# Expert results scattered by token: a name column in the routed rows, indirect stores in the tile loop, plain loads of the picks, eight dense items in front and a lag of one

## The chip, the cores and the metric

One core of a Trainium2 chip. The time is that of the device in microseconds (us) for one execution; lower is better. Of several runs the median is given.

## What is computed

Eight images of three channels and 256 x 256 pixels are turned to grey and filtered for edges; each image is then a sequence of 256 tokens of width 256. An attention block with a window (16 heads) and a GELU layer of 1024 follow, and then the mixture of experts, which is where the change lies:

```python
def _L0_ffn_ref(x, gate_w, w1, w3, w2, sw1, sw3, sw2):
    N_EXPERTS = 16; TOP_K = 4
    xf = x.reshape(-1, dim)                                  # 2048 tokens of 256
    probs = jax.nn.softmax(xf @ gate_w.T, axis=-1)
    top_w, top_idx = jax.lax.top_k(probs, TOP_K)
    top_w = top_w / jnp.sum(top_w, axis=-1, keepdims=True)
    combine = jnp.zeros((T, N_EXPERTS)).at[rows, top_idx].set(top_w)
    act = jax.nn.silu(einsum(xf, w1)) * einsum(xf, w3)       # hidden width 128
    eout = jnp.einsum('teh,edh->ted', act, w2)
    moe_out = jnp.einsum('ted,te->td', eout, combine)
    shared = jax.nn.silu(xf @ sw1.T) * (xf @ sw3.T) @ sw2.T
    return (moe_out + shared).reshape(bsz, seq_len, dim)
```

The result of each layer is added to its input. All in float32; the matmuls are done in a high and a low part.

## The kernel before, in words

The kernel writes the streams of the five engines by hand: TensorE (`pe`), VectorE (`dve`), ScalarE (`act`), GpSimd (`pool`) and SyncE (`sp`, which only issues DMAs). Each stream is in order, and they meet through named semaphores.

*Stages.* Up to about 385 us the images go through grey, filter and attention; SyncE also fills a scratch tensor `xs` in HBM with zeros from the tile `pattern` (`prefill`, seven DMAs, each queued ahead of the load of a later image). Then the GELU layer runs for blocks of 512 tokens (b = 0 to 3), up to about 487 us.

*Routing.* The tokens of blocks 0 to 2 (ROUTED = 3, 12 token tiles of 128) are computed only at their four experts. `rows_norm(b)` on ScalarE writes a block's normalised rows to `XR` (two buffers); VectorE finds for each of four picks a slot in `xs`, where each expert has a region (`slots`, tile `index`); `scatter(b)` on GpSimd writes the rows there, 16 indirect DMAs for a block. `tile_table` makes a table of 64 tiles of 128 rows, each of one expert.

*Tile loop.* A step p of 32 (DUOS) treats two tiles: SyncE loads them from `xs` into `xt` (`load_tiles`, three buffers), TensorE turns them (`turn_tiles`), multiplies with the expert's weights (`tile_hidden`), turns the hidden part (`turn_hidden`), multiplies again (`tile_out`); ScalarE and VectorE split and combine in between (`tile_x`, `tile_rest`, `tile_gate`, `tile_product`, `tile_hidden_high`, `tile_hidden_low`); ScalarE copies the result to `tile_y` (`tile_result`, three buffers) and GpSimd stores it back to the rows of `xs` that it came from, at an address that it reads from the table.

*Picks.* After the last store GpSimd gathers the rows of the four picks of each token tile from `xs` into `got` (GOT = 4 buffers), four indirect DMAs for each of the 12 tiles; ScalarE scales them with the gates (`picks_scale`), VectorE adds them to `Hb` (`picks_add`), SyncE stores the result.

*Dense items.* The list DENSE has 20: the shared expert for the four blocks, and the 16 experts for block 3, whose tokens all go through all experts. The first BEFORE of them stand ahead of the tile loop, where the scatters are still under way, and the rest after it. There a tile of picks is scaled and added with each item from item BEFORE + LAG on. The hidden layer of an item needs two banks, and the next item's `dense_hidden` stands ahead of an item's `dense_out` on TensorE.

## Time and profile before

| | |
|---|---|
| median of 3 runs | 708.05 us (705.75 to 713.18) |
| profiled execution, its own time | 706.0 us |
| its span from the first to the last instruction | 703.7 us |
| TensorE, VectorE, ScalarE, GpSimd busy | 608.3, 478.6, 376.7, 338.8 us |
| granted TensorE clock, mean | 0.948 |

An engine's busy time counts its compute instructions; on GpSimd the issue of an indirect DMA is counted too. In the rows L12 is line 12 of the kernel, PE is TensorE, DVE VectorE, ACT ScalarE, POOL GpSimd and SPq the queue of DMAs of SyncE; "out<-in" are the names of the tiles, and what stands in brackets at the end is the idle time ahead of the instruction and what ended it. Times in a timeline count from the start of the span.

### The profile page before, as it was taken

How to read it: one execution, taken by the hardware profiler on the slowest of the kernel's cores; microseconds unless marked ns; L12 is line 12 of the kernel's file. 1: busy time of each engine (PE TensorE's matmuls, PEld its weight loads, DVE VectorE, ACT ScalarE, POOL GpSimd, SP SyncE). 2: the span in 40 equal slices, each digit the busy share in tenths (PEclk: the TensorE clock that was granted, in tenths of full speed). 3: DMA queues.
4: the chain of work that ended last, by engine and by line, in shares of the span. 5: the costliest groups of instructions: out<-in, count | busy, mean ns of one | idle time of the engine just before them, and what ended most of it. 6: DMA issues, size and time to landing. Idle time of an engine off the chain costs nothing.

```text
span 703.7 us, 13474 instructions
## 1 busy us (share of the span) xinstructions
PE 608.3 (86%) x3883; PEld 469.0 (67%) x3883; DVE 478.6 (68%) x1167; ACT 376.7 (54%) x1015; POOL 338.8 (48%) x316
## 2 busy tenths in 40 slices
PE   1478988989899898998997979889799999999892
PEld 0355665746657566575665968778579999987772
DVE  4446768679686896869874647575885555448885
ACT  3144545546455374554757567672555666544553
POOL 3471442715436263312364655747752333337773
PEclk9788999989999899899999999999999999999996
DMA  3310807135080440714001203415234555423443
GB/s 114 89 46 25 269 1 251 44 124 170 1 289 2 161 130 1 246 45 149 0 1 29 86 0 114 139 62 182 105 106 143 178 171 180 146 73 113 128 130 110
DMA packets 58925, 76.61 MB, mean 109 GB/s; under 512 B 7016, under 2 KB 50936, under 8 KB 58616
## 3 DMA queue, kind: packets, MB, share of 16 engines
q1 hardware_dynamic: 51192, 54.98, 25.0%
q0 software_dynamic: 7680, 20.98, 8.7%
q8 instruction: 26, 0.43, 0.2%
q14 instruction: 27, 0.22, 0.1%
HBM read 31.75 MB, written 44.04 MB: 108 GB/s over the span
## 4 chain that ended last, share of the span: by engine, by line
PE 42%; DVE 27%; ACT 11%; issue 10%; POOL 5%; DMA 3%; DVEq 0%; SPq 0%; ACTq 0%; POOLq 0%
PE bank L591 18%; PE bank L601 5%; POOL picked L577 5%; PE bank L635 4%; PE bank L699 4%; ACT prob L1051 3%; DVE root L1306 3%; PE bank L715 3%; DVE negmax L1393 2%; DVE root L1309 2%; PE bank L904 2%; PE bank L656 2%; DVE root L1311 2%; DVE pT L1399 2%; DMA picked<-xs,index 2%
## 5 line engine op out<-in xcount | busy, mean ns | idle before, releaser
L1051 ACT ACTIVATE prob<-bank,negmax 128x128 f32<-128x128 f32 (+1 forms) x256 | 105.0, 426 | 65.1 <-DVE negmax L1393 64.9
L699 PE MATMUL bank<-idf,prob 128*128 128x128 f32 x384 | 64.8, 293 | 14.7 <-ACT prob L1051 14.7
L1399 DVE COPY pT<-bank 128x512 f32<-128x512 f32 x96 | 65.5, 682 | 12.5 <-PE bank L699 12.5
L1393 DVE TENSOR_REDUCE negmax<-bank 128x2 f32<-128x512 f32 (+1 forms) x96 | 64.7, 680 | 3.8 <-PE bank L690 3.1
L570 POOL DMA_DIRECT2D xs<-tile_y x64 | 34.7, 541 | 67.2 <-issue 67.2
L553 POOL DMA_INDIRECT xs<-XR,index x48 | 48.4, 1009 | 30.1 <-DVE index L1587 16.4
L699 PEld LDWEIGHTS bank<-idf,prob 128*128 128x128 f32 x384 | 42.0, 144 | 28.6 <-ACT prob L1051 19.3
L450 POOL TENSOR_TENSOR qkr<-rcos,rsin 128x512 f32<-128x512 f32 x16 | 20.3, 1270 | 84.5 <-DVE rsin L1359 84.5
L690 PEld LDWEIGHTS bank<-QKT 64*128 64x128 f32 x256 | 35.4, 185 | 32.6 <-issue 32.6
L577 POOL DMA_INDIRECT picked<-xs,index x48 | 48.3, 1007 | 16.8 <-issue 15.0
L1051 ACT ACTIVATION_READ_ACCUMULATOR prob<-bank,negmax 128x1 f32 x256 | 54.0, 211 | 0.0
L690 PE MATMUL bank<-QKT 64*128 64x128 f32 (+1 forms) x256 | 53.1, 307 | 0.0
L591 PE MATMUL bank<-XT,W 128*128 128x512 f32 x160 | 53.1, 394 | 0.0
L601 PE MATMUL bank<-gray,bands 128*128 128x512 f32 x144 | 38.6, 414 | 15.6 <-DVE halo_band L1472 15.6
L591 PE MATMUL bank<-W,sh_high 128*128 128x256 f32 x160 | 33.2, 306 | 15.1 <-DVE sh_low L1662 15.0
L591 PE MATMUL bank<-W,Xhigh 128*128 x256 | 45.5, 300 | 0.4 <-issue 0.4
L601 PEld LDWEIGHTS bank<-gray,bands 128*128 128x128 f32 x144 | 27.2, 197 | 21.1 <-DVE halo_band L1472 15.6
L591 PE MATMUL bank<-w2high,G 128*128 128x256 f32 x128 | 38.2, 299 | 2.8 <-POOL Glow L533 2.8
L656 PE MATMUL bank<-idf,qks 128*128 128x128 f32 x256 | 36.8, 284 | 4.3 <-POOL qks L456 2.7
L591 PEld LDWEIGHTS bank<-W,sh_high 128*128 128x128 f32 x160 | 26.8, 204 | 20.2 <-DVE sh_low L1662 19.8
L456 POOL TENSOR_TENSOR qks<-qkr,qks 128x512 fp32r<-128x512 f32 x32 | 40.0, 1281 | 0.4 <-ACT qks L1024 0.3
L635 PE MATMUL bank<-wqk,hT 128*128 128x512 f32 x64 | 39.1, 766 | 1.2 <-ACT hT L1006 1.2
(206 smaller groups left out, 1657.6 us busy)
## 6 DMA issues: line engine op xcount, KB each, us to landing
xs<-pattern SPq DMA_DIRECT2D x6, 4224.0 KB, 14.7
xt<-xs SPq DMA_DIRECT2D x64, 128.0 KB, 2.2
xs<-tile_y POOLq DMA_DIRECT2D x64, 128.0 KB, 2.2
staged<-in_expertsT SPq DMA_DIRECT2D x17, 384.0 KB, 3.9
xin<-in_x SPq DMA_DIRECT2D x24, 256.0 KB, 7.1
result<-Hb SPq DMA_DIRECT2D x16, 128.0 KB, 2.0
xs<-pattern SPq DMA_DIRECT2D x1, 1280.0 KB, 11.2
w<-in_w1T SPq DMA_DIRECT2D x1, 1024.0 KB, 4.9
```

Source lines behind the costliest of these rows:

```text
L456: pool.tensor_tensor(qks[:, t, qk, :, low], qkr[:, t, qk].unsqueeze(2).broadcast_to([P, HEADS, 2, HD]), qks[:, t, qk, :, high].bitcast(F32 ...
L553: pool.indirect_dma_start(out=xs, out_offset=bass.IndirectOffsetOnAxis(ap=index[:, b, t, k:k + 1], axis=0), in_=XR[:, b % 2, t], in_offset ...
L577: pool.indirect_dma_start(out=got[t % GOT][:, k], out_offset=None, in_=xs, in_offset=bass.IndirectOffsetOnAxis(ap=index[:, t // BT, t % BT ...
L591: mm = pe.matmul(dst, left, right, start=(first and n == 0), stop=(last and n == len(steps) - 1))
L601: pe.matmul(Fb[f][:], bands[:, left, f, dx], gray[:, v, right, :, dx:dx + D], start=(dx == 0 and n == 0), stop=False)
L635: mm = pe.matmul(Fb[1 - t][:], hT[:, c, t * P:t * P + P], wqk[:, c], start=(c == 0), stop=(c == KC - 1))
L656: mm = pe.transpose(Fb[1 - half][:, j * P:j * P + P], qks[:, t, qk, heads].rearrange("p h a d -> p (h a d)").bitcast(F32), idf[:])
L690: mm = pe.matmul(S[k][:, slot * keys:slot * keys + keys], QKT[r, u, 0, pair, 0:P] if k == 0 else QKT[r, u, 0, pair, P:T], QKT[r, u, 1, pai ...
L699: mm = pe.transpose(TP[n % 2][:, q * P:q * P + P], prob[:, n % 2, q * P:q * P + P], idf[:])
L1051: a = act.activation(prob[:, n % 2, h * keys:h * keys + keys], S[k][:, h * keys:h * keys + keys], ACT.Exp, bias=negmax[:, u, n, h:h + 1], ...
L1393: dve.tensor_reduce(negmax[:, u, n, 0:heads], S[k][:].rearrange("p (h k) -> p h k", h=heads), AX.X, ALU.max, negate=True).then_inc(sem["ne ...
L1399: dve.tensor_copy(pT[:, n // 3 % 2, 4 * (n % 3):4 * (n % 3) + 4], TP[n % 2][:].rearrange("p (q k) -> p q k", q=4)).then_inc(sem["pT_copied ...
```

## The change

The rows of `XR`, `xt`, `pattern` and `xs` become one element longer (ROW = 257). The last element is a name: the row of a new tensor `ys` at which the result for this token and pick belongs. ScalarE writes the name of pick 0 ahead of the rows of a block; GpSimd scatters pick 0 of the four token tiles, then adds 1 to the name column of a tile and scatters its next pick, and so on; each addition waits until the scatter of that tile before it has landed. After blocks 0 and 1 GpSimd waits for all their scatters and signals `block_sent`, for which ScalarE's norm two blocks later waits.

In the tile loop VectorE takes the names out of each loaded tile (`tile_index`; rows that hold no token have the name 0 and get a row of their own in a spill part of `ys`), and GpSimd stores both results of a step with indirect DMAs to `ys`. The four picks of a token lie side by side there, so that SyncE loads those of a token tile with one plain DMA of 512 KB; the 48 gathers are gone. BEFORE goes from 6 to 8 and LAG from 3 to 1.

```diff
-BEFORE = 6
+BEFORE = 8
 GOT = 4
-LAG = 3
+LAG = 1
+ROW = D + 1
+SPILL = TILE_MAX * P
...
-            pattern = sb("pattern", [P, D], until=phase)
+            pattern = sb("pattern", [P, ROW], until=phase)
...
-        xt = sb("xt", [P, XTS, 2, D])
+        xt = sb("xt", [P, XTS, 2, ROW])
...
-        XR = sb("XR", [P, 2, BT, D])
+        XR = sb("XR", [P, 2, BT, ROW])
...
-        first = sb("first", [P, 3, EXPERTS])
+        first = sb("first", [P, 4, EXPERTS])
+        where = sb("where", [P, DUOS, 2], I32)
...
-                sp.dma_start(xs_tiles[:, at(j, count)], pattern[:].unsqueeze(1).broadcast_to([P, count, D])
+                sp.dma_start(xs_tiles[:, at(j, count)], pattern[:].unsqueeze(1).broadcast_to([P, count, ROW])
                              ).then_inc(sem["prefilled"], 16)
...
             def load_tiles(p):
                 w(sp, sem["turned"], p - XTS + 1)
+                w(sp, sem["where_ready"], p - XTS + 1)
                 for z in range(2):
                     sp.dma_start(xt[:, p % XTS, z], xs[bass.ds(row_of(2 * p + z), P), :]).then_inc(xt_loaded[p % XTS], 16)
 
             sp.wait_ge(sem["table_ready"], 1)
-            for b in range(ROUTED):
-                sp.wait_ge(scattered[b], 16 * BT * TOPK)
+            for t in range(BT):
+                sp.wait_ge(scattered[t], 16 * TOPK * ROUTED)
             for p in range(DUOS):
                 load_tiles(p)
-            for t in range(RTILES):
+
+            picks = ys[SPILL:SPILL + RTOK * TOPK].rearrange("(t p k) d -> p t k d", p=P, k=TOPK)
+
+            def load_picks(t):
+                w(sp, sem["picks_added"], t - GOT + 1)
+                sp.dma_start(got[t % GOT][:], picks[:, t]).then_inc(got_in[t % GOT], 16)
+
+            def store_out(t):
                 sp.wait_ge(sem["picks_added"], t + 1)
                 sp.dma_start(ov[:, t], Hb[:, t]).then_inc(sem["out_stored"], 16)
+
+            for n in range(YTS):
+                sp.wait_ge(y_stored[n], 32 * len(range(n, DUOS, YTS)))
+            for t in range(RTILES):
+                load_picks(t)
+                if t >= GOT:
+                    store_out(t - GOT)
+            for t in range(RTILES - GOT, RTILES):
+                store_out(t)
...
             def scatter(b):
                 pool.wait_ge(sem["slots_ready"], b + 1)
-                pool.wait_ge(sem["xf_ready"], BT * (b + 1))
-                for t in range(BT):
-                    for k in range(TOPK):
+                pool.wait_ge(sem["xf_ready"], (BT + 1) * (b + 1))
+                for k in range(TOPK):
+                    for t in range(BT):
+                        if k > 0:
+                            pool.wait_ge(scattered[t], 16 * (TOPK * b + k))
+                            name = XR[:, b % 2, t, D:ROW]
+                            pool.tensor_scalar(name, name, 1.0, None, ALU.add).then_inc(sem["renamed"], 1)
+                            pool.wait_ge(sem["renamed"], BT * ((TOPK - 1) * b + k - 1) + t + 1)
                         pool.indirect_dma_start(
                             out=xs, out_offset=bass.IndirectOffsetOnAxis(ap=index[:, b, t, k:k + 1], axis=0),
-                            in_=XR[:, b % 2, t], in_offset=None).then_inc(scattered[b], 16)
+                            in_=XR[:, b % 2, t], in_offset=None).then_inc(scattered[t], 16)
+                if b + 2 < NBLK:
+                    for t in range(BT):
+                        pool.wait_ge(scattered[t], 16 * TOPK * (b + 1))
+                    pool.sem_inc(sem["block_sent"], 1)
...
             for p in range(DUOS):
+                pool.wait_ge(sem["where_ready"], p + 1)
                 pool.wait_ge(sem["y_ready"], p + 1)
-                for z, stored in enumerate((y_stored, odd_stored)):
-                    i = WORDS + 2 * p + z
-                    row = pool.value_load(table[0:1, i:i + 1], min_val=0, max_val=SLOTS + (SPARE - 1) * P)
-                    pool.dma_start(xs[bass.ds(row, P), :], tile_y[:, p % YTS, z]).then_inc(stored[p % YTS], 16)
-            for n in range(YTS):
-                pool.wait_ge(y_stored[n], 16 * len(range(n, DUOS, YTS)))
-                pool.wait_ge(odd_stored[n], 16 * len(range(n, DUOS, YTS)))
-            for t in range(RTILES):
-                w(pool, sem["picks_added"], t - GOT + 1)
-                for k in range(TOPK):
+                for z in range(2):
                     pool.indirect_dma_start(
-                        out=got[t % GOT][:, k], out_offset=None, in_=xs,
-                        in_offset=bass.IndirectOffsetOnAxis(ap=index[:, t // BT, t % BT, k:k + 1], axis=0)
-                        ).then_inc(got_in[t % GOT], 16)
+                        out=ys, out_offset=bass.IndirectOffsetOnAxis(ap=where[:, p, z:z + 1], axis=0),
+                        in_=tile_y[:, p % YTS, z], in_offset=None).then_inc(y_stored[p % YTS], 16)
...
+            for n in range(4, BEFORE - 2):
+                dense_hidden(n)
+                dense_out(n - 1)
             dense_hidden(BEFORE - 2)
...
                 if b >= 2:
-                    act.wait_ge(scattered[b - 2], 16 * BT * TOPK)
+                    act.wait_ge(sem["block_sent"], b - 1)
+                if b < ROUTED:
+                    act.activation(XR[:, b % 2, :, D:ROW], first[:, 3, BT * b:BT * b + BT].unsqueeze(2), ACT.Identity
+                                   ).then_inc(sem["xf_ready"], 1)
...
+            def tile_index(p):
+                dve.wait_ge(xt_loaded[p % XTS], 32 * (p // XTS + 1))
+                dve.scalar_tensor_tensor(out=where[:, p], in0=first[:, 3, RTILES:RTILES + 2], scalar=float(2 * P * p),
+                                         in1=xt[:, p % XTS, :, D], op0=ALU.add, op1=ALU.max
+                                         ).then_inc(sem["where_ready"], 1)
...
             tile_rest(1)
+            tile_index(0)
+            tile_index(1)
             for p in range(DUOS):
                 tile_product(p)
                 if p + 2 < DUOS:
                     tile_rest(p + 2)
+                    tile_index(p + 2)
...
-    route = np.zeros((P, 3, EXPERTS), np.float32)
+    route = np.zeros((P, 4, EXPERTS), np.float32)
+    route[:, 3, 0:RTILES] = SPILL + TOPK * (P * np.arange(RTILES)[None, :] + tile[:, None])
+    route[:, 3, RTILES:RTILES + 2] = P * np.arange(2)[None, :] + tile[:, None]
...
-    xs = nc.dram_tensor("xs", (SLOTS + SPARE * P, D), F32).ap()
+    xs = nc.dram_tensor("xs", (SLOTS + SPARE * P, ROW), F32).ap()
+    ys = nc.dram_tensor("ys", (SPILL + RTOK * TOPK, D), F32).ap()
```

GpSimd's queue from the last weight subtraction ahead of the scatters on, before (`W` are the split weights, `XR` the rows):

```order
L545 TENSOR_TENSOR W<-staged,W 128x768 [waits w_high] x5
L553 DMA xs<-XR,index 26624x256 [waits xf_ready,slots_ready]
L553 DMA xs<-XR,index 26624x256 x15
L553 DMA xs<-XR,index 26624x256 [waits xf_ready,slots_ready]
L553 DMA xs<-XR,index 26624x256 x15
```

and now:

```order
L564 TENSOR_TENSOR W<-staged,W 128x768 [waits w_high] x5
L577 DMA xs<-XR,index 26624x257 [waits xf_ready,slots_ready]
L577 DMA xs<-XR,index 26624x257 x3
L575 TENSOR_SCALAR XR<-XR 128x1 [waits scattered0]
L577 DMA xs<-XR,index 26624x257 [waits renamed]
L575 TENSOR_SCALAR XR<-XR 128x1 [waits scattered1]
L577 DMA xs<-XR,index 26624x257 [waits renamed]
L575 TENSOR_SCALAR XR<-XR 128x1 [waits scattered2]
L577 DMA xs<-XR,index 26624x257 [waits renamed]
```

Between the scatters of picks 1 to 3 stand 12 additions to the name column for each block, and the tiles alternate.

GpSimd's queue where the tile loop begins, before (`table` is the table of tiles):

```order
L545 TENSOR_TENSOR W<-staged,W 128x768 [waits w_high] x5
L569 TENSOR_LOAD table [waits y_ready]
L569 ISA x2
L570 ISA
L570 DMA xs<-tile_y 128x256
L569 TENSOR_LOAD table
```

and now:

```order
L564 TENSOR_TENSOR W<-staged,W 128x768 [waits w_high] x5
L597 DMA ys<-tile_y,where 14336x256 [waits y_ready,where_ready]
L597 DMA ys<-tile_y,where 14336x256
L597 DMA ys<-tile_y,where 14336x256 [waits y_ready,where_ready]
L597 DMA ys<-tile_y,where 14336x256
```

A store has lost its read of the table and its register work, and has become indirect.

ScalarE's queue where the first picks are scaled, before (`sh_silu` and `sh_high` are steps of a dense item, `tile_y` the result of the last tiles):

```order
L1204 ACTIVATE sh_silu<-bank0 128x512 [waits sh_prod,sh_h_done]
L1232 ACTIVATE tile_y<-bank5 128x512 [waits odd_stored1,y_stored1,y_done]
L1209 ACTIVATE sh_high<-sh_hid 128x512 [waits sh_out_done,sh_prod]
L1204 ACTIVATE sh_silu<-bank1 128x512 [waits sh_prod,sh_h_done]
L1209 ACTIVATE sh_high<-sh_hid 128x512 [waits sh_out_done,sh_prod]
L1204 ACTIVATE sh_silu<-bank0 128x512 [waits sh_prod,sh_h_done]
L1209 ACTIVATE sh_high<-sh_hid 128x512 [waits sh_out_done,sh_prod]
L1204 ACTIVATE sh_silu<-bank1 128x512 [waits sh_prod,sh_h_done]
L1209 ACTIVATE sh_high<-sh_hid 128x512 [waits sh_out_done,sh_prod]
L1273 ACTIVATE picked0<-picked0,gates 128x256 [waits got0,gates_ready]
L1273 ACTIVATE picked0<-picked0,gates 128x256 x3
```

and now:

```order
L1229 ACTIVATE sh_silu<-bank0 128x512 [waits sh_prod,sh_h_done]
L1256 ACTIVATE tile_y<-bank5 128x512 [waits y_stored1,y_done]
L1234 ACTIVATE sh_high<-sh_hid 128x512 [waits sh_out_done,sh_prod]
L1229 ACTIVATE sh_silu<-bank1 128x512 [waits sh_prod,sh_h_done]
L1234 ACTIVATE sh_high<-sh_hid 128x512 [waits sh_out_done,sh_prod]
L1300 ACTIVATE picked0<-picked0,gates 128x256 [waits got0,gates_ready]
L1300 ACTIVATE picked0<-picked0,gates 128x256 x3
L1229 ACTIVATE sh_silu<-bank0 128x512 [waits sh_prod,sh_h_done]
L1234 ACTIVATE sh_high<-sh_hid 128x512 [waits sh_out_done,sh_prod]
```

The scaling of the first picks stood behind the fourth item of the tail and now stands behind the second; the `sh_silu` of the item after it is queued behind the scaling in both.

## Rows read from the trace of the kernel before

**Rows 1.** GpSimd's timeline in the tail: last store, first and last gather.

```profile
628.56 0.54 POOL L570 DMA_DIRECT2D xs<-tile_y  x1 [0.60 <-issue]
631.57 1.20 POOL L577 DMA_INDIRECT picked<-xs,index  x1 [2.47 <-issue]
...
693.00 1.21 POOL L577 DMA_INDIRECT picked<-xs,index  x1 [0.30 <-issue]
```

**Rows 2.** VectorE's timeline in the tail: start us, us, what, idle before it.

```profile
625.54 0.69 DVE L1657 TENSOR_TENSOR sh_hid<-sh_silu,bank 128x512 f32<-128x512 f32 x1 [2.55 <-ACT sh_silu L1204]
...
629.00 0.69 DVE L1657 TENSOR_TENSOR sh_hid<-sh_silu,bank 128x512 f32<-128x512 f32 x1 [1.38 <-ACT sh_silu L1204]
...
633.18 0.69 DVE L1657 TENSOR_TENSOR sh_hid<-sh_silu,bank 128x512 f32<-128x512 f32 x1 [1.32 <-ACT sh_silu L1204]
...
663.90 0.68 DVE L1657 TENSOR_TENSOR sh_hid<-sh_silu,bank 128x512 f32<-128x512 f32 x1
...
668.40 0.68 DVE L1657 TENSOR_TENSOR sh_hid<-sh_silu,bank 128x512 f32<-128x512 f32 x1
...
689.73 0.68 DVE L1657 TENSOR_TENSOR sh_hid<-sh_silu,bank 128x512 f32<-128x512 f32 x1
...
697.99 0.69 DVE L1686 TENSOR_TENSOR picked<-picked 128x512 f32<-128x512 f32 x1 [1.51 <-ACT picked L1273]
```

**Rows 3.** Windows, columns in the first row.

```profile
core 0: us, PE busy (x) PEld busy (x) DVE busy (x) ACT busy (x) POOL busy (x), PEclk, DMA share, GB/s
497.60:500.40 2.80, 2.74 (x13) 2.74 (x14) 2.39 (x17) 0.00 (x0) 2.19 (x3) 0.50 0.28 102
...
530.00:620.00 90.00, 89.78 (x709) 84.80 (x709) 45.50 (x89) 54.82 (x119) 31.42 (x58) 1.00 0.51 161
```

**Rows 4.** TensorE's timeline in the front: the turn of the first tile.

```profile
520.53 0.60 PE L904 MATMUL bank<-idf,xt 128*128 128x128 f32 x4
```

**Rows 5.** SyncE's timeline, 425 to 705 us: the loads of tiles.

```profile
512.68 95.45 SPq L407 DMA_DIRECT2D xt<-xs  x64
```

**Rows 6.** GpSimd's scatters: last of block 0 and 1, first and last of 2.

```profile
459.50 0.96 POOL L553 DMA_INDIRECT xs<-XR,index  x1 [0.30 <-issue]
...
487.97 0.96 POOL L553 DMA_INDIRECT xs<-XR,index  x1 [0.30 <-issue]
489.84 0.96 POOL L553 DMA_INDIRECT xs<-XR,index  x1 [0.91 <-DVE index L1587]
...
509.20 0.96 POOL L553 DMA_INDIRECT xs<-XR,index  x1 [0.30 <-issue]
```

**Rows 7.** GpSimd's groups by form: the smallest tensor operation.

```profile
L539 POOL TENSOR_TENSOR gatelow<-gate,gatehigh 128x32 fp32r<-128x32 f32 x1 | 0.3, 259 | 0.0
```

**Rows 8.** ScalarE's timeline: the norm of block 2.

```profile
466.64 2.06 ACT L1152 ACTIVATE XR<-Hb,bias,root 128x256 f32<-128x256 f32 x4
```

**Rows 9.** DMA view: KB each, us to landing.

```profile
xs<-pattern SPq DMA_DIRECT2D x6, 4224.0 KB, 14.7
...
wqk<-in_wqkT SPq DMA_DIRECT2D x1, 512.0 KB, 3.7
```

**Rows 10.** Page, part 5: busy us, mean ns, idle before.

```profile
L570 POOL DMA_DIRECT2D xs<-tile_y x64 | 34.7, 541 | 67.2 <-issue 67.2
L553 POOL DMA_INDIRECT xs<-XR,index x48 | 48.4, 1009 | 30.1 <-DVE index L1587 16.4
```

**Rows 11.** VectorE's timeline in the tile loop.

```profile
540.79 0.42 DVE L1707 TENSOR_TENSOR tile_low<-bank,tile_high 128x256 fp32r<-128x256 f32 x1 [0.29 <-ACT tile_high L1226]
```

**Rows 12.** ScalarE's timeline: last tile result, scaling of the last picks.

```profile
625.62 0.60 ACT L1232 ACTIVATE tile_y<-bank 128x512 f32<-128x512 f32 x1
...
696.25 1.70 ACT L1273 ACTIVATE picked<-picked,gates 128x256 f32<-128x256 f32 x4 [3.58 <-DMA picked<-xs,index]
```

**Rows 13.** GpSimd's timeline in the picture stage: the third image.

```profile
87.16 4.51 POOL L436 TENSOR_SCALAR xin<-xin 128x512 f32<-128x512 f32 x3 [3.42 <-DMA xin<-in_x]
...
103.16 1.18 POOL L444 TENSOR_TENSOR gray<-xin,gray 128x512 fp32r<-128x512 f32 x1 [7.51 <-ACT gray L1000]
```

More of the change, by code:

```diff
@@ L84 @@
 xfT_done xfT_copied xfT_low gate_high gate_low gateT_done gateT_copied gate_done gate_max gate_shift gate_exp top_ready keys_set replaced picked
-sum_ready combine_ready masked ranked slot_part counted slots_ready gates_ready scattered0 scattered1 scattered2
+sum_ready combine_ready masked ranked slot_part counted slots_ready gates_ready scattered0 scattered1 scattered2 scattered3
 tile_part tile_turned table_ready
-ffn_loaded staged0 staged1 staged2 staged3 staged4 w_high w_low w_mid w_late pattern_set ones16_set prefilled
+ffn_loaded staged0 staged1 staged2 staged3 staged4 w_high w_low w_mid w_late  ones16_set prefilled
 sh_h_done sh_silu sh_prod sh_high sh_low sh_out_done sh_acc
 xt_loaded0 xt_loaded1 xt_loaded2 turned x_high x_low h_done silu_done hid_ready hT_done hid_high hid_low y_done y_ready
-y_stored0 y_stored1 y_stored2 odd_stored0 odd_stored1 odd_stored2 got0 got1 got2 got3 picks_scaled pick_part picks_added out_stored
+y_stored0 y_stored1 y_stored2 where_ready renamed block_sent got0 got1 got2 got3 picks_scaled pick_part picks_added out_stored
 """.split()
@@ L95, in build @@
           wqkT, wvT, woT, ls1_rows, n1w, n1b, n2w, n2b, w1T, b1, w2T, b2_rows, ls2_rows,
-          gateT, expertsT, before_me, route, word_places, xs, out):
+          gateT, expertsT, before_me, route, word_places, xs, ys, out):
     with ExitStack() as ctx:
@@ L180, in build @@
             halo_band = sb("halo_band", [HALO, 2, 2, NT, P], F32R, phase)
-            sb("between", [P, 3142 - 512 - 2560], until=phase)
+            sb("between", [P, 3142 - 512 - 2560 - 1], until=phase)
             x1 = sb("x1", [P, 2, NT, D], until=phase)
@@ L282, in build @@
         y_stored = tuple(sem[f"y_stored{n}"] for n in range(YTS))
-        odd_stored = tuple(sem[f"odd_stored{n}"] for n in range(YTS))
         got_in = tuple(sem[f"got{n}"] for n in range(GOT))
@@ L290, in build @@
         CREDIT_HIDDEN, CREDIT_LOW = GELUS, 1
-        scattered = tuple(sem[f"scattered{b}"] for b in range(ROUTED))
+        scattered = tuple(sem[f"scattered{t}"] for t in range(BT))
         ranks = bank[7][:, P:P + (BT + 1) * EXPERTS].rearrange("p (k e) -> p k e", e=EXPERTS)
@@ L494, in step @@
                     h2_low(i - 1)
-            pool.memset(pattern[:], 0.0).then_inc(sem["pattern_set"], 1)
+            pool.memset(pattern[:], 0.0).then_inc(sem["memset_done"], 1)
             pool.memset(ones16[:], 1.0).then_inc(sem["ones16_set"], 1)
@@ L814, in turn_experts_input @@
                 for half in range(2):
-                    pe.wait_ge(sem["xf_ready"], NT * (2 * b + half + 1))
-                    turn(turn_bank[half], XR[:, b % 2, 2 * half:2 * half + 2]).then_inc(sem["xfT_done"], 1)
+                    pe.wait_ge(sem["xf_ready"], NT * (2 * b + half + 1) + min(b + 1, ROUTED))
+                    turn(turn_bank[half], XR[:, b % 2, 2 * half:2 * half + 2, 0:D]).then_inc(sem["xfT_done"], 1)
             def gate_product(b):
@@ L1253, in _ @@
             gate_exp(last)
+            for n in range(4, BEFORE - 2):
+                dense_silu(n)
+                dense_high(n)
+            weights_high(15)
             dense_silu(BEFORE - 2)
             dense_high(BEFORE - 2)
-            weights_high(15)
             dense_silu(BEFORE - 1)
@@ L1270, in picks_scale @@
                 act.wait_ge(sem["gates_ready"], 3 * (t // BT + 1))
[L1271 removed]
+                act.wait_ge(got_in[t % GOT], 16 * (t // GOT + 1))
                 for k in range(TOPK):
@@ L1750, in _ @@
             dense_low(3)
-            dense_product(BEFORE - 2)
-            dense_add(BEFORE - 3)
-            dense_low(BEFORE - 2)
-            combine(last)
+            for n in range(4, BEFORE - 1):
+                dense_product(n)
+                dense_add(n - 1)
+                dense_low(n)
+                if n == 4:
+                    combine(last)
             dense_product(BEFORE - 1)
@@ L1845 @@
     result = nc.dram_tensor("result", (NIMG, T, D), F32, kind="ExternalOutput").ap()
-    xs = nc.dram_tensor("xs", (SLOTS + SPARE * P, D), F32).ap()
-    build(nc, xs=xs, out=result, **aps)
+    xs = nc.dram_tensor("xs", (SLOTS + SPARE * P, ROW), F32).ap()
+    ys = nc.dram_tensor("ys", (SPILL + RTOK * TOPK, D), F32).ap()
+    build(nc, xs=xs, ys=ys, out=result, **aps)
     r = run_bass_kernel_spmd(nc, [{f"in_{k}": v for k, v in arrays.items()}], core_ids=[0])
```

10 lines of the change are left out of this document (4 added, 6 removed).

## The prediction

> **What bounds the kernel now.** I read the timelines of the last 220 us first, then the windows, then the waits. The reader is to see three stretches. Call the shared item of four blocks and the sixteen expert items of the last block n = 0 to 19; each is a `dense_hidden`, `dense_silu`, `dense_product`, `dense_high`, `dense_low`, `dense_out`, `dense_add`.
>
> The tail (items 6 to 19, from 625.5 us on) is paced by the gathers. GpSimd issues 48 of them, the first at 631.57 and the last at 693.00, with 0.30 us ahead of each: (693.00 - 631.57) / 47 = 1.31 us for one, 5.2 us for the four of a token tile [rows 1]. While no picks are added an item takes 633.18 - 629.00 = 4.18 us, TensorE's own pace; where the picks lie ready it takes 668.40 - 663.90 = 4.50 us, which is what VectorE has to do for an item and a tile of picks: it waits for nobody in between. But from item 8 on the products average (689.73 - 633.18) / 11 = 5.14 us [rows 2]. The last picks wait for the last gather: VectorE idles 1.51 us for them and the span ends 5.7 us after that wait [rows 2].
>
> The tile loop (32 steps, about 526 to 625 us) is TensorE's: 89.78 us busy of 90 [rows 3]. A step takes about 3.05 us.
>
> The front (items 0 to 5) covers the scatters. TensorE turns the first tile at 520.53 directly behind an item [rows 4]; SyncE asked for it at 512.68 [rows 5], so that load has some 5 us of cover.
>
> **Scatters with a name column.** 36 of the 48 scatters now follow a `tensor_scalar` of 128x1 and a wait for it; the wait for the scatter four places earlier costs nothing (it was issued 5 us before; one lands 512.68 - 510.16 = 2.5 us after its instruction ends [rows 5, 6]). Price x of a rename: below, 0.1 us; the smallest tensor operation here, 32 times as long, takes 0.26 us [rows 7]. I take x = 0.3 (0.2 for the operation, 0.1 for its semaphore), with 0.1 and 0.8 as ends, the upper one because a rename can stand behind VectorE's port use. What it moves:
> - Block 0's last scatter ends at 460.46; now 12 x 0.3 = 3.6 later, and ScalarE's norm of block 2 waits for its landing through `block_sent`: 460.46 + 3.6 + 2.5 = 466.6, against 466.64 where the norm starts [rows 6, 8]. Cost 0, with no cover left.
> - Block 1 ends at 488.93 + 3.6, and GpSimd now waits 2.5 us for the landing: 495.0 in place of the 489.84 at which block 2 began. Block 2 needs 510.16 - 489.84 = 20.3 us and 3.6 more: 518.9, landed 521.4, which is 8.7 us later than before [rows 5, 6].
> - Queued behind block 2 on GpSimd are the five late weight subtractions; each has two items more time. Behind the wait on SyncE are the tile loads. The first tile was turned at 520.53 and now comes two items later, about 528.9; a tile asked for at 521.5 is in by 525.2 even at the 3.7 us of a load four times its size [rows 4, 9]. Cost 0, cover 3.7 us.
>
> **Two items moved to the front.** 2 x 4.18 = 8.4 us ahead of the tile loop [rows 2]. Hardly less: TensorE has only short gaps there. Weight slots 1 to 4 that items 4 to 7 use are split long before. T, the product with which the tail begins, moves from 625.54 to 633.9.
>
> **Tile loop.** GpSimd loses per step two table reads and two direct stores of 0.54 us and gets two indirect ones; the nearest row is the scatter, 1.01 us and 0.30 between: 2.6 us of a 3.05 us step [rows 6, 10]. Nobody waits for it: ScalarE reuses a buffer three steps (9 us) later. `tile_index`, 128x2, is 32 instructions on VectorE of some 0.15 us; VectorE waits 0.29 us for ScalarE at that place in each step [rows 11]. SyncE's reload of a tile buffer waits for it too, some 1.7 us later than for the turn, of 9 us. I take 0; ends 0 and 0.3 us a step.
>
> **Rows of 1028 bytes.** The seven fills of the scratch tensor, the scatters and the tile loads write or read rows off the 1024 grid. A fill lands in 14.7 us [rows 9]; no row here shows an odd pitch. I take no cost; rival below.
>
> **The tail.** Counted from T, which I set to 0:
> - the last tile result is copied at 0.1 to 0.7 [rows 12]; GpSimd starts 0.3 later, two issues of 0.96 with 0.30 between: 3.2; landing 2.5: 5.7.
> - SyncE loads the first four picks as one piece of 512 KB. The row of that size and shape lands in 3.7 us [rows 9]: 9.4. Ends: 2.0 us, which is what the last gather took to its user (696.25 - 694.21 [rows 1, 12]), and 6.
> - ScalarE scales, VectorE adds: before, from 696.25 to 699.6, 3.4 us [rows 2, 12]: 12.8. **Behind that, with lag 1, stands the product of item 10.** Without the wait it would be at 3.5 + 4.2 = 7.7; the short lag costs 5.1 us.
> - in that wait TensorE runs dry for some 5 us. After its idle 4.26 us before 497.66 the granted clock was 0.50 for 2.8 us (1.2 in place of 2.4 GHz) [rows 3]. Half of 2.8 us, 1.4, of which the 0.3 us of slack in each later item takes back a part: 0.7.
> - nine items to the product of item 19 at VectorE's 4.50 (four loads are in flight, each has 18 us): 40.5.
> - from there to the end of the span it was 703.7 - 689.73 = 14.0, less the 1.5 us wait for the last gather: 12.5 [rows 2].
>
> Sum: 633.9 + 12.8 + 0.7 + 40.5 + 12.5 = **700.4**, against the span of 703.7: -3.3 us. The items after the first picks win (5.14 - 4.50) on nine or ten of them, 6 us, the end wins 1.5, the two items that are no longer in the tail win 2 x 5.14, and the front takes 8.4 and the short lag 5.1 back. On the profiled execution's 706.0 that is 702.7; on the median of the runs, 708.05, it is 704.7. I give 703.5, between them.
>
> **Rivals.**
> *The front is half free and the first load quick.* TensorE's few waits in the front are filled by the new items (up to 1.6 us) and the load lands in 2 us in place of 3.7: 3.3 us more, 700. For it: 8.4 is an upper price. Against: items 4 and 5 stand there already at TensorE's pace. Chance 0.20.
>
> *Renames hold the chain up (slower than before).* It decides from x = 0.3 at the norm of block 2 and from about 0.45 at the first tile. At x = 0.8 the norm is late by 460.46 + 9.6 + 2.5 - 466.64 = 5.9 us, and everything with it. Block 1, whose slots are known at 467.5, starts at 472.6, 4.9 late, and is landed at 488.9 + 4.9 + 9.6 + 2.5 = 505.9; block 2 then ends at 535.8 and the first tile is in at 542, against a turn wanted at 534.8: 7 us more. 703.5 + 13 = 716. For it: GpSimd's scatters do not all take 0.96 us, their mean is 1.01 [rows 10], so something stretches them. Against: even the operation with 32 columns is 0.26 us. Chance 0.13.
> The Trainium skill, "SBUF — State Buffer", section "Who interferes with whom", says that a VectorE instruction with both inputs in SBUF and a GpSimd instruction that reads SBUF share a port pair, and that the later one waits for the whole of the earlier. The `Glow` and `sh_low` subtractions are of that kind, so by this page some renames would wait up to 0.7 us each. If every fourth did for half of that, an estimate from the page, x would be 0.4 and the sum 1.2 us larger; the row with the mean of 1.01 us neither shows nor excludes it.
>
> *The odd pitch slows the fills.* In the picture stage the next image's load is queued behind a fill; GpSimd waited 3.42 us for it at 87.16 and had 7.51 us to spare afterwards [rows 13]. It decides from a fill of about 22 us; at twice 14.7 the third image is 7.2 us late and each of the next ones a little: 712 to 716. Nothing in the trace speaks for it but that no such row occurs. Chance 0.10.
>
> *The indirect stores bound the tile loop.* From 3.05 / 2 = 1.52 us for one store. At 1.7 us: 32 x 0.35 = 11 us, 714. The single scatters and gathers stay at 0.96 to 1.4 us. Chance 0.07.
>
> **The numbers.** Forecast 0.50, quick front and load 0.20, the three slow ones 0.30 together. The range reaches from the quick case with a little more, 697, to 714, which leaves out the worst of the slow cases and, with both ends, some 0.15 to 0.2. About 1% (7 us) is what a measurement of this kernel can tell from no change. Faster by over 1% is most of the quick case and the lucky end of the forecast: 0.22. Slower by over 1% is most of the slow cases: 0.22. Within 1%: 0.56.
>
> **What would show it.** In the new profile: GpSimd's renames at about 0.2 us and the scatters 1.55 us apart; block 2 landed near 521; TensorE turning the first tile near 529 with no wait for a DMA; GpSimd's indirect stores 3.05 us a pair; the first load of picks landed some 9.4 us after T; one VectorE wait of about 5 us for `picked`, then items at 4.50 us with none. I am wrong if the scatters are over 1.7 us apart, if a fill takes over 22 us, if steps of the loop grow over 3.1 us, or if the items stay above 4.7 us after the first load: then VectorE is not what paces them.

## The result, and the profile after

The changed kernel takes 710.52 us in the median against 706.90 us for the kernel before (20 runs each): a ratio of 1.0073, with a 95% interval of 1.0047 to 1.0098. The ratio is taken from the fast executions of each kernel alone, so it is not the quotient of the two medians. The forecast was 703.5, half a per cent faster; it came out 0.7% slower, so it moved the other way, though within the 1% that I had given 0.56. Measured once more beside some of the experiments it took 709.76 us, with a ratio of 1.0017 whose interval (0.9966 to 1.0067) takes in no change.

The profiled execution has a span of 712.0 us. Part of that is chance: block 0's first scatter stands at 442.18 us, 439.79 before, while the kernels below, which share the code up to there, have it between 433.69 and 442.18. So I count from that scatter to the end: 269.8 us against 263.9, +5.9, and +5.0 in a second profile of the changed kernel. The forecast, counted so, was -3.3.

The tail first, as in [rows 2]: VectorE's timeline of the changed kernel.

```profile
644.97 0.69 DVE L1684 TENSOR_TENSOR sh_hid<-sh_silu,bank 128x512 f32<-128x512 f32 x1 [2.56 <-ACT sh_silu L1229]
648.44 0.69 DVE L1684 TENSOR_TENSOR sh_hid<-sh_silu,bank 128x512 f32<-128x512 f32 x1 [1.39 <-ACT sh_silu L1229]
656.22 0.69 DVE L1713 TENSOR_TENSOR picked<-picked 128x512 f32<-128x512 f32 x1 [4.92 <-ACT picked L1300]
657.74 0.68 DVE L1684 TENSOR_TENSOR sh_hid<-sh_silu,bank 128x512 f32<-128x512 f32 x1
...
673.17 0.68 DVE L1684 TENSOR_TENSOR sh_hid<-sh_silu,bank 128x512 f32<-128x512 f32 x1
...
700.21 0.68 DVE L1684 TENSOR_TENSOR sh_hid<-sh_silu,bank 128x512 f32<-128x512 f32 x1
```

The tail as a whole does what was forecast. From T (644.97) to the product of item 10 it is 12.77 us (12.8 said), behind one wait of 4.92 us (5.1 said); from 673.17 on six items take (700.21 - 673.17) / 6 = 4.51 us each (4.50 said); from T to the end of the span it is 67.0 us (66.5 said), 78.2 before. The three items from 657.74 to 673.17 take 15.4 us in place of 13.5, though; that comes back under "Tail" below.

The front doesn't. Four timelines of the changed kernel follow, one for each engine: GpSimd, SyncE's queue, VectorE, TensorE.

```profile
442.18 1.20 POOL L577 DMA_INDIRECT xs<-XR,index  x1 [8.18 <-DVE index L1614]
466.44 1.06 POOL L577 DMA_INDIRECT xs<-XR,index  x1 [0.28 <-POOL XR L575]
...
500.29 0.96 POOL L577 DMA_INDIRECT xs<-XR,index  x1 [2.72 <-DMA xs<-XR,index]
...
524.13 0.23 POOL L575 TENSOR_SCALAR XR<-XR 128x1 f32<-128x1 f32 x1
524.63 1.06 POOL L577 DMA_INDIRECT xs<-XR,index  x1 [0.28 <-POOL XR L575]
525.73 7.09 POOL L564 TENSOR_TENSOR W<-staged,W 128x768 fp32r<-128x768 f32 x4
```

```profile
529.97 26.20 SPq L410 DMA_DIRECT2D xt<-xs  x15
```

```profile
525.40 7.97 DVE L1689 TENSOR_TENSOR sh_low<-sh_hid,sh_high 128x512 fp32r<-128x512 f32 x1
533.48 0.69 DVE L1684 TENSOR_TENSOR sh_hid<-sh_silu,bank 128x512 f32<-128x512 f32 x1
```

```profile
525.89 0.62 PE L610 MATMUL bank<-XT,W 128*128 128x512 f32 x2
533.43 0.80 PE L610 MATMUL bank<-W,sh_high 128*128 128x256 f32 x2 [6.92 <-DVE sh_low L1689]
...
539.32 0.60 PE L923 MATMUL bank<-idf,xt 128*128 128x128 f32 x4
```

One VectorE instruction, the `sh_low` of a dense item, lasts 7.97 us. It is the same operation on the same tile as nineteen others, which take 0.68. Below I call such a stretched instruction a stand. This one ends 0.55 us after a row of four weight subtractions of GpSimd (525.73 + 7.09 = 532.82). TensorE waits 6.92 us for it, and starts again at half its clock:

```profile
core 0: us, PE busy (x) PEld busy (x) DVE busy (x) ACT busy (x) POOL busy (x), PEclk, DMA share, GB/s
526.00:533.40 7.40, 0.51 (x3) 0.09 (x1) 7.37 (x1) 0.60 (x1) 6.81 (x4) 0.78 0.22 62
533.40:536.80 3.40, 3.37 (x14) 3.28 (x15) 1.97 (x5) 0.34 (x1) 0.00 (x0) 0.50 0.39 115
```

In these windows of the changed kernel the granted clock is 0.50 for 3.4 us after the stand (1.2 in place of 2.4 GHz), with TensorE busy throughout: about 1.7 us of its work lost. When the first tile is turned at 539.32 no wait for its load is shown; the stand had covered it.

The kernel before had the same two operations beside each other, in rows that I had passed over: GpSimd, then VectorE.

```profile
510.18 5.45 POOL L545 TENSOR_TENSOR W<-staged,W 128x768 fp32r<-128x768 f32 x3
```

```profile
514.70 1.49 DVE L1662 TENSOR_TENSOR sh_low<-sh_hid,sh_high 128x512 fp32r<-128x512 f32 x1
```

There the row of three began at 510.18 and had 0.9 us left when `sh_low` came; it lasted 0.8 us longer than the others of its kind. The scatters with renames end 13 us later (counted from the first one), and the row now starts right beside a `sh_low`.

### The profile page after: what moved, and what is told of

Its sections match the earlier page's. It is cut to its first block, busy times and chain, and to the rows that moved or that the text cites. A ratio compares the mean times of both kernels' runs of the same rounds, so it can differ in the third digit from the quotient of the medians.

```text
span 712.0 us, 13250 instructions
## 1 busy us (share of the span) xinstructions
PE 613.6 (86%) x3883; PEld 473.2 (66%) x3883; DVE 484.8 (68%) x1199; ACT 376.4 (53%) x1018; POOL 332.4 (47%) x304
## 4 chain that ended last, share of the span: by engine, by line
PE 42%; DVE 28%; ACT 12%; issue 10%; POOL 4%; DMA 2%; DVEq 1%; SPq 0%; ACTq 0%; POOLq 0%
PE bank L610 17%; PE bank L620 5%; PE bank L654 4%; PE bank L718 4%; PE bank L734 3%; DVE root L1333 3%; ACT prob L1073 3%; DVE negmax L1420 2%; POOL xs L577 2%; DVE root L1336 2%; ACT picked L1300 2%; PE bank L675 2%; PE bank L923 2%; DVE root L1338 2%; DVE pT L1426 2%
## 5 line engine op out<-in xcount | busy, mean ns | idle before, releaser
L1073 ACT ACTIVATE prob<-bank,negmax 128x128 f32<-128x128 f32 (+1 forms) x256 | 105.0, 426 | 65.1 <-DVE negmax L1420 65.0
L597 POOL DMA_INDIRECT ys<-tile_y,where x64 | 61.9, 968 | 42.0 <-DVE where L1721 28.7
L577 POOL DMA_INDIRECT xs<-XR,index x48 | 51.9, 1082 | 26.9 <-POOL XR L575 10.0
L610 PE MATMUL bank<-XT,W 128*128 128x512 f32 x160 | 54.7, 404 | 0.0
L455 POOL TENSOR_SCALAR xin<-xin 128x512 f32<-128x512 f32 x21 | 31.3, 1504 | 17.8 <-DMA xin<-in_x 17.1
```

Of the source, the lines that this page charges most:

```text
L577: pool.indirect_dma_start(out=xs, out_offset=bass.IndirectOffsetOnAxis(ap=index[:, b, t, k:k + 1], axis=0), in_=XR[:, b % 2, t], in_offset ...
L597: pool.indirect_dma_start(out=ys, out_offset=bass.IndirectOffsetOnAxis(ap=where[:, p, z:z + 1], axis=0), in_=tile_y[:, p % YTS, z], in_off ...
L610: mm = pe.matmul(dst, left, right, start=(first and n == 0), stop=(last and n == len(steps) - 1))
L1073: a = act.activation(prob[:, n % 2, h * keys:h * keys + keys], S[k][:, h * keys:h * keys + keys], ACT.Exp, bias=negmax[:, u, n, h:h + 1], ...
```

## The experiments

The kernel before had medians of 706.1 to 708.0 beside them. The ratio is against the kernel before, run on the same chip, with its 95% interval. The changed kernel did not run beside gap, lag2, defer, no_names, three8, front6, ahead6, odd_fill and drained, so differences to it are given against both of its medians, 710.52 and 709.76. The last three columns count in the profiled execution from block 0's first scatter: the turn of the first tile, T (the product with which the tail begins), the end of the span.

| kernel | median, us | ratio | turn | T | end |
|---|---|---|---|---|---|
| before | 706.90 | 1 | 80.7 | 185.8 | 263.9 |
| changed | 710.52 | 1.0073 (1.0047 to 1.0098) | 97.1 | 202.8 | 269.8 |
| changed, again | 709.76 | 1.0017 (0.9966 to 1.0067) | 96.4 | 202.1 | 268.9 |
| gap | 704.34 | 0.9981 (0.9943 to 1.0019) | 90.7 | 197.6 | 264.3 |
| drained | 704.16 | 0.9973 (0.9935 to 1.0011) | 92.0 | 198.0 | 264.1 |
| lag2 | 706.31 | 1.0010 (0.9988 to 1.0032) | 98.7 | 204.3 | 266.2 |
| gap_lag | 698.90 | 0.9899 (0.9861 to 0.9938) | 89.2 | 196.5 | 259.0 |
| defer | 708.83 | 1.0075 (1.0037 to 1.0112) | 96.4 | 201.9 | 268.0 |
| no_names | 709.85 | 1.0050 (1.0024 to 1.0077) | 96.8 | 202.3 | 268.9 |
| three8 | 694.72 | 0.9868 (0.9789 to 0.9947) | 87.6 | 194.5 | 256.9 |
| three8, again | 699.57 | 0.9935 (0.9899 to 0.9972) | 89.1 | 195.9 | 258.4 |
| front6 | 704.31 | 0.9971 (0.9934 to 1.0008) | 87.6 | 194.9 | 261.3 |
| ahead6 | 704.16 | 0.9972 (0.9929 to 1.0015) | 90.0 | 198.6 | 264.7 |
| b8 | 715.88 | 1.0170 (1.0097 to 1.0243) | 89.1 | 193.5 | 272.0 |
| odd_fill | 705.97 | 0.9970 (0.9932 to 1.0009) | 81.5 | 186.5 | 265.3 |

### gap: GpSimd lets VectorE go first

```diff
             for k in range(MID_LOW, EXPERTS + 1):
+                pool.wait_ge(sem["sh_low"], min(k - MID_LOW + BEFORE - 2, BEFORE))
                 weights_low(k, "w_late")
```

> The changed kernel, in which GpSimd waits for a sh_low of VectorE (the fifth item's, the next two items', then no more) ahead of each late weight subtraction, in place of running four of them in a row at 525.73 us. Theory 1 (the shared port): in the changed kernel VectorE's sh_low at 525.40 lasted 7.97 us against 0.68 because it stood against this run of four; with gaps every sh_low of the front is at 0.7 to 1 us, TensorE's wait of 6.9 us for it goes, the first tile (asked for at 530) becomes what is late next by 1 to 2 us, and the time falls by 5 to 7 us against the changed kernel: 704 to 706. Theory 2 (the late first tile is what costs): TensorE only waits at another place, the first tile is turned at 538 to 539.3 as now, and the time stays within 1.5 us of the changed kernel.

704.34, which is 6.2 and 5.4 us less than the changed kernel's two medians; in the profile the end comes 5.5 and 4.6 us earlier. GpSimd and VectorE of this kernel:

```profile
524.91 1.83 POOL L564 TENSOR_TENSOR W<-staged,W 128x768 fp32r<-128x768 f32 x1 [0.46 <-DVE sh_low L1690]
528.86 1.82 POOL L564 TENSOR_TENSOR W<-staged,W 128x768 fp32r<-128x768 f32 x1 [2.12 <-DVE sh_low L1690]
```

```profile
524.14 0.68 DVE L1690 TENSOR_TENSOR sh_low<-sh_hid,sh_high 128x512 fp32r<-128x512 f32 x1
...
528.11 0.68 DVE L1690 TENSOR_TENSOR sh_low<-sh_hid,sh_high 128x512 fp32r<-128x512 f32 x1
```

The stand and TensorE's wait for it are gone, and as theory 1 said the first tile is late next, by 1.2 us. The same two engines, the same instructions, only the order in time differs. The last three subtractions are still a row, from 534.19 on, and now stand beside the first steps of the tile loop: TensorE waits there 0.81 us for a `tile_hid` and 1.35 us for the load of a tile.

### drained: the same row, separated

The stand could be one instruction waiting for one instruction, or for the whole row. Here each subtraction waits for the one before it, and for nothing of VectorE:

```diff
             for k in range(MID_LOW, EXPERTS + 1):
+                if k > MID_LOW:
+                    pool.wait_ge(sem["w_late"], k - MID_LOW)
                 weights_low(k, "w_late")
```

> The changed kernel, in which each late weight subtraction of GpSimd after the first waits for the one before it to be finished (its own semaphore, no wait for VectorE). The four still stand one behind the other at 525 us. Theory 1 (VectorE is shut out because the next subtraction is issued before the last has ended): a gap of 0.1 to 0.3 us opens between two subtractions, sh_low gets in at the first of them, lasts 2 us or less in place of 6.4 to 8, and the time falls by 4 to 6 us, to that with the gaps that wait for VectorE. Theory 2 (GpSimd wins each time it asks, however short the gap): sh_low stands the whole run of four again, 7 us or more, and the time is that of the changed kernel or up to 1 us more.

GpSimd, then VectorE:

```profile
523.22 8.25 POOL L564 TENSOR_TENSOR W<-staged,W 128x768 fp32r<-128x768 f32 x4
```

```profile
522.89 2.72 DVE L1691 TENSOR_TENSOR sh_low<-sh_hid,sh_high 128x512 fp32r<-128x512 f32 x1
...
528.25 1.54 DVE L1691 TENSOR_TENSOR sh_low<-sh_hid,sh_high 128x512 fp32r<-128x512 f32 x1
```

`sh_low` began 0.3 us ahead of the row as in the changed kernel, and ended some 0.6 us after the first subtraction (523.22 and about 1.83 us). That is a little more than the 2 us of theory 1. The row takes 8.25 in place of 7.09 us, which is the price of the gaps, and the time is that of gap. So the length of the stand comes from issuing the row back to back.

### lag2 and gap_lag: the short lag

`LAG = 2` in place of 1, alone and together with the edit of gap.

> The changed kernel with a lag of 2 in place of 1: the first picks are added one item later, and two tiles of picks are left behind the last item in place of one. Theory 1 (the wait behind the short lag costs what the trace shows, 5.1 us, and a leftover pick costs 2.6 us): VectorE's product of item 11 comes 4.5 us earlier counted from the product of item 8, the end 2.6 us later; in all 2 to 3 us less than the changed kernel. Theory 2 (the tail is bound by what TensorE and VectorE have to do, and the wait only moves): within 1 us of the changed kernel.

> The changed kernel with two of the three edits, the gaps ahead of GpSimd's late subtractions and the lag of 2; block 2 waits for the landing of block 1 as in the changed kernel. Theory 1 (the first tile is what is late next, so the earlier scatters were worth 2 to 3 us once the gaps are there): 2 to 3 us more than with all three edits, some 702. Theory 2 (the earlier scatters are worth nothing): the time of all three.

lag2 takes 4.2 and 3.5 us less than the changed kernel's two medians. Its tail from T is 266.2 - 204.3 = 61.9 us against 67.0: the wait for the first picks is 0.57 us in place of 4.92, the granted clock stays at 1.00 behind it (0.50 for 6 us in the changed kernel), and the leftover tile of picks costs 1.5 us, not 2.6. Its front is a little worse (T at 204.3), with a `sh_low` of 7.97 us as before. gap_lag gives both: 698.90, 1% faster than the kernel before. Theory 1 of gap_lag, that the earlier scatters would be worth 2 to 3 us more, is not borne out: three8, measured on the same chip, took 699.57 us, and in its two profiles the end comes 2.1 and 0.6 us earlier (256.9 and 258.4 against 259.0). gap_lag still has a stand. Its last three subtractions run beside `tile_index`, the instruction that the change itself adds on VectorE; GpSimd, then VectorE:

```profile
530.87 5.41 POOL L564 TENSOR_TENSOR W<-staged,W 128x768 fp32r<-128x768 f32 x3 [2.19 <-DVE sh_low L1690]
```

```profile
532.87 3.42 DVE L1722 SCALAR_TENSOR_TENSOR where<-first,xt 128x2 int32<-128x2 f32 x2
```

TensorE waits 2.52 us for the `tile_hid` that VectorE makes next.

### defer: block 2 does not wait for block 1

```diff
+                        if k == 0 and b == 2:
+                            pool.wait_ge(scattered[t], 16 * TOPK * b)
+                            if t == BT - 1:
+                                pool.sem_inc(sem["block_sent"], 1)
...
-                if b + 2 < NBLK:
+                if b == 0:
```

> The changed kernel, in which GpSimd does not wait for the landing of block 1 before it starts on block 2: each scatter of block 2 waits only for the one four places earlier, and block_sent is raised at the fourth. Theory 1 (this wait of 2.7 us is in the chain to the first tile): block 2 starts 2.4 us earlier and the first tile is asked for at about 527.5; as the late subtractions start 2.4 us earlier too, they meet another sh_low, or the same one for a longer time (up to 7 us), and the time stays within 2 us of the changed kernel. Theory 2 (the late first tile sets the front): 2.4 us less.

SyncE asks for the first tile 84.0 us after the first scatter (87.8 in the changed kernel), yet the turn stays at 96.4. The row of three now meets another VectorE instruction, a copy of 16 columns, and TensorE waits 5.51 us for the `sh_low` behind it. GpSimd, then VectorE:

```profile
517.92 5.40 POOL L564 TENSOR_TENSOR W<-staged,W 128x768 fp32r<-128x768 f32 x3
```

```profile
517.30 6.06 DVE L1585 COPY keys<-top 128x16 f32<-128x16 f32 x1
```

### no_names: without the renames

> The changed kernel without the 36 renames and the waits for them. Left out: the names; expert results are stored in tile order and the picks are read from there, so that every transfer keeps its size and number. Prices the renames. Theory 1 (renames cost 0.34 us each plus stretched ones): scatters stand 1.26 us apart, a block of 16 takes 20.5 us in place of 25.3, block 2 is landed near 516, the first tile is asked for some 13 us earlier, and the four subtractions of GpSimd move to about 512; what that gives in time depends on whether a sh_low stands against them: 3 to 8 us less than the changed kernel. Theory 2 (the front is bound elsewhere, by the two items): within 1.5 us of the changed kernel.

The scatters take 20.5 to 23.3 us a block and the first tile is asked for at 78.9 in place of 87.8. Of these 9 us nothing arrives at the end: 268.9. The row of three stands against `sh_low` at 512.41 us, which lasts 6.12 us, and TensorE waits 4.99 us for it. Theory 1 missed the size. Theory 2 had it, but not for its reason: a stand as large as before is there. The renames delay the scatters, but what costs is what the row behind the scatters meets.

### three8, ahead6 and front6: how many items in front

three8 is gap, lag2 and defer together, with eight items. front6 is the changed kernel with six items and a lag of 2. ahead6 is three8 with six items, and each rename issued one scatter ahead of the one that needs it:

```diff
+                        n = BT * k + t + 1
+                        if BT <= n < BT * TOPK:
+                            rename(n // BT, n % BT)
```

> Three edits of the changed kernel together: gaps ahead of GpSimd's late subtractions, block 2 not waiting for the landing of block 1, a lag of 2. Eight items in front. Theory 1 (the port stand, the late first tile and the short lag are separate costs): the gaps give 5 to 6 us, the lag 3, and the earlier scatters the 2.7 us that TensorE still waits for tiles with gaps alone: 9 to 11 us less than the changed kernel, 699 to 701 against a kernel before of 706. Theory 2 (they share their time): the gain of the gaps alone, 704.

> The kernel with the three edits and eight items in front once more, with more rounds, because the first time gave a wide interval. From its trace, counted from the first scatter of block 0 to the end: 256.9 us against 263.9 in the kernel before, 7.0 us less; the rest of the 11 us between the medians would be chance. Theory 1: 698 to 700 against 706 for the kernel before (a ratio of 0.989 to 0.992). Theory 2 (the whole 11 us are real): 0.985 or less.

> The changed kernel with six items in front as before the change, and a lag of 2 so that all twelve tiles of picks are added beside items 8 to 19. Theory 1 (the front cost 17 us for two items because one sh_low stood 7.3 us against GpSimd's run): the first tile, asked for at the same time after the scatters, is turned with a wait of some 8 us of TensorE for its load, no sh_low stands against the four subtractions, the product with which the tail begins comes 6 to 9 us earlier than in the changed kernel, the tail takes 67 us from there: 5 to 8 us less than the changed kernel. Theory 2 (two more items are needed as cover for the scatters): TensorE's wait for the first tile takes back all of the 8.4 us and the longer tail adds: the time of the changed kernel or up to 3 us more.

> The three edits with six items in front, and each rename issued one scatter ahead of the one that needs it. Theory 1: a scatter with its rename takes 1.5 us in place of 1.6, block 2 is landed some 76.5 us after the first scatter of block 0 (87.8 in the changed kernel), the first tile is turned 81 to 83 us after it as in the kernel before, the tail takes 67 us: 8 to 11 us less than the kernel before, 695 to 698. Theory 2 (the scatters with renames are too slow for six items): TensorE waits 4 us or more for the first tile, and the time is that with eight items or more, 700 to 704.

The first median of three8 (694.72) rests on four runs, and its profile has an early first scatter; twelve runs give 699.57, as theory 1 of the second expectation had it; the ratio, 0.9935, is a little nearer to 1 than it said.

front6 came out as theory 1 said: TensorE waits 7.58 us for the first tile, no `sh_low` stands, T is at 194.9. It takes 6.2 and 5.4 us less than the changed kernel, although it lacks the cover; part of that is the lag, and against lag2, which has the same lag, it is 2.0 us, or 4.9 in the profiles. The row of four does hold VectorE up here too, but at another instruction. GpSimd, then VectorE:

```profile
520.71 7.08 POOL L564 TENSOR_TENSOR W<-staged,W 128x768 fp32r<-128x768 f32 x4
```

```profile
520.39 7.49 DVE L1591 SCALAR_TENSOR_TENSOR pick<-repl,gexp 128x64 f32<-128x64 f32 x1
```

TensorE waits for its load in that time, so the profile shows no wait of TensorE for this stand.

ahead6 fell: block 2 needs 23.8 us in place of 25.4, but in block 1 a rename waited 4.56 us for a landing, so that block took 30.3 us, and TensorE waited 8.95 us for the first tile.

### b8: eight items in front of the kernel before

> The kernel before with eight items in front in place of six, and nothing else: picks are still gathered one by one, with a lag of 3. Theory 1 (the tail of the kernel before is paced by GpSimd's 48 gathers, which start when the tile loop ends): the two items take 8.4 us in front and give nothing back, VectorE waits longer for picks: 7 to 9 us more than the kernel before. Theory 2 (the items fill waits in front, or the tail shortens by their work): within 3 us of the kernel before.

The forecast priced the two items at 8.4 us: here the turn moves by 89.1 - 80.7 = 8.4 and T by 7.7. The tail is no shorter, because it waits for gathers; the last three additions of picks on VectorE:

```profile
695.36 0.69 DVE L1692 TENSOR_TENSOR picked<-picked 128x512 f32<-128x512 f32 x1 [1.47 <-ACT picked L1279]
700.48 0.69 DVE L1692 TENSOR_TENSOR picked<-picked 128x512 f32<-128x512 f32 x1 [3.51 <-ACT picked L1279]
705.74 0.69 DVE L1692 TENSOR_TENSOR picked<-picked 128x512 f32<-128x512 f32 x1 [3.65 <-ACT picked L1279]
```

Without the plain loads the eight items cost 8.1 us in the profile, and 9.0 us between the medians. With them, and with the gaps, they give something: gap_lag ends at 259.0, front6 with six items and the same lag at 261.3, though front6 lacks the gaps.

### odd_fill and the changed kernel again

odd_fill is the kernel before, with rows of 1028 bytes in the seven fills alone.

> The kernel before, in which only the seven fills write rows of 1028 bytes; every scatter, store, load and gather stays at 1024. Theory 1 (the odd rows made the fills of the changed kernel slower, 19.0 us in place of 14.7, with no one waiting for them): a fill lands in 19 us here too, the loads of images in 9 in place of 7, and the time is that of the kernel before within 1 us. Theory 2 (they cost the 2 us by which the changed kernel's picture stage was late in its profile): 1.5 to 2.5 us more than the kernel before.

> The changed kernel itself beside the others on the same chip. Expected: 3 to 4 us more than the kernel before, sh_low at 7.97 us against the run of four subtractions again, and a first scatter of block 0 that starts anywhere between 434 and 442 us after the span's start, since the kernels that share this code up to there did; theory 2, that the picture stage of the changed kernel is slower by its odd rows, has it at 442 again.

A fill lands in 17.1 us in place of 14.7 (19.0 and 17.7 in the two profiles of the changed kernel), and nobody waits for it: 705.97 against 706.12. The changed kernel's second profile has the first scatter at 439.18. The fills cost nothing here, and the 2.4 us at the start of its first profile are chance. Its `sh_low` lasted 6.43 us this time: it came 1.3 us after the row had begun, and ended 0.55 us after the row again.

## Why the prediction was wrong, point by point

- **Scatters with a name column.** The failed step is its last, which put the subtractions and the first tile at "Cost 0": "Queued behind block 2 on GpSimd are the five late weight subtractions; each has two items more time." They do have the time; what I did not ask is what they do to VectorE while they run. They held a `sh_low` for 7.97 us, and TensorE waited for it. The forecast had the turn at 528.9 - 439.8 = 89.1 us after the first scatter; it is 97.1. TensorE's wait of 6.92 us and the 1.7 us lost at the low clock are 8.6, and without the stand (gap) the turn comes 6.4 us earlier, where it then waits 1.2 us for its load. The price x was 0.3; undisturbed, two scatters with a rename stand 1.60 us apart in place of 1.26, so x is 0.34; eight of the 36 renames took 0.37 to 1.03 us in place of 0.23, and with these and stretched scatters a block grew by 4.6 to 5.6 us, 0.39 to 0.47 for each of twelve. The tile was asked for at 87.8 in place of 81.6: 4.4 us of it the scatters, 1.8 the last landing, 4.3 us in place of 2.5. That is 6.2 us, over the cover of 3.7: the cover, too, was mis-sized. Behind the stand it was not felt, but it is part of the reason why taking the stand away is not enough. Counted from the first scatter the forecast's end was 260.6, the changed kernel's is 269.8, and that of gap is 264.3: of these last 3.7 us 1.6 lie ahead of the turn and 1.9 in the tile loop.
- **Two items in front.** 8.4 us was right (b8).
- **Tile loop.** 0 was right within 0.6 us: from the turn to T it is 105.7 us against 105.0. It does not hold once the gaps push GpSimd's last row into the loop: 106.9 us in gap and 107.3 in gap_lag, where TensorE waits behind `tile_index`. A store takes 0.97 us.
- **Odd pitch.** Right on the time; the fill grew by 16 to 29% all the same.
- **Tail.** Its sum was right within 0.5 us, and its first term within 0.03. Two others missed and largely cancelled. The low clock behind the wait was put at 0.7 us: TensorE, idle for 4.50 us, ran at a granted clock of 0.50 from 660.6 to 666.6, 6.0 us and not 2.8, and the three items up to 673.17 took 1.9 us more than 3 x 4.50. The end was put at 12.5 and took 712.0 - 700.21 = 11.8. That the sum fits so well is in part luck.
- **Rivals.** "Renames hold the chain up" had its condition half fulfilled (x near 0.45) and gave 716, by a chain in which the blocks of scatters hold each other up; the time went up as it said, but less, and through the stand; no_names shows that shorter scatters give nothing back while the row behind them makes a stand. The indirect stores and the fills did not decide.
- **The page.** The Trainium skill, "SBUF — State Buffer", section "Who interferes with whom", stood in the forecast as a price for GpSimd's renames, as if only GpSimd could be the later one. It says that whoever issues first holds the pair and the other blocks. For the renames the trace agrees: beside two weight subtractions of VectorE (449.70 to 451.51) a rename lasted 1.03 us, to 451.59. But VectorE can be the other, and here its instruction is one that TensorE waits for. The traces agree that operations with two inputs in SBUF and copies are the victims (`sh_low`, `pick`, `where`, `keys<-top`). They do not agree that it is blocked only for the other's instruction: every `sh_low`, the `pick` and the copy lasted to the end of the back-to-back row that they met, in the kernel before too, and drained shows that a gap between two instructions ends it. Nor can the order be read from the records: the `sh_low` of the changed kernel begins 0.33 us ahead of the row, that of its second profile 1.26 us after the row had begun, and both are held.

What stays open: in gap, three8 and ahead6 a VectorE operation of two columns got in between the second and the third subtraction of a row (two of them took 1.71 us together), in gap_lag it stood to the end (3.42). What decides at such a boundary, no run shows. Nor is it settled why the tiles were asked for 2.6 to 3.3 us after the last scatter in some profiles of the kernels with names, and 4.3 to 4.5 in others (changed, changed again, drained).

## What to carry to other kernels

When an edit moves a run of GpSimd work in time, look not only at who waits for it but at which VectorE instructions with two inputs in SBUF, and which copies, will stand beside it (those that the edit adds, too), and whether TensorE waits for one of them; an unusual maximum beside a low median of one form in the trace (7.97 beside 0.68 us, or 1.49 in the kernel before) is the sign. Break such a run with a wait, even for its own previous instruction. Only then tune how much work stands in front: the change was worth 1% after all (gap_lag, 698.9 us), with one wait in a loop and a lag of 2.

## What the hardware showed that I had not expected

- A row of GpSimd subtractions issued back to back can hold a VectorE instruction with two inputs in SBUF, or a copy, to the end of the row: 7.97, 7.97, 7.49 and 6.43 us beside a row of four (7.08 to 7.14 us long), 6.12 and 6.06 beside three (5.3 to 5.4). With a wait between the subtractions: 2.72. In four profiles (gap, three8 twice, ahead6) an instruction of two columns got in within the row.
- An indirect DMA of GpSimd that waited for a semaphore of its own engine lasts 1.06 us in most cases, one that waited for nothing 0.96.
- With rows of 1028 bytes a fill of 4.2 MB landed in 17.1 to 19.0 us (odd_fill and the changed kernel); with 1024 in 14.7.
